# Expert tiles of a decoder layer: the down product as three products of rounded parts

**Profiler page.** How to read it: one execution, slowest core, us unless ns; L and a number is a source line. 1 busy time by engine, 2 the same in 40 slices (tenths; PEclk the granted TensorE clock), 3 DMA queues, 4 the chain that set the end, 5 groups by cost and what they waited for, 6 DMA issues and landing times. The chain is left out here.

```text
span 1612.2 us, 32910 instructions
## 1 busy us (share of the span) xinstructions
PE 1467.3 (91%) x8665; PEld 1183.1 (73%) x8666; DVE 1038.8 (64%) x3154; ACT 763.8 (47%) x2010; POOL 645.4 (40%) x834
## 2 busy tenths in 40 slices
PE   5999999999999999968999799997764999999997
PEld 4888888887878788746777677777763777777775
DVE  5777777777877777756888888887663233333222
ACT  3877777777777777743222323311332323323332
POOL 2111111111111111015888368863664555555553
PEclk9999999999999999989999999995556999999999
DMA  7444433333433343545111431104973555555652
GB/s 204 117 111 106 100 81 98 79 99 100 104 100 99 96 104 92 174 179 209 56 55 47 156 127 54 52 26 145 214 168 79 100 100 97 97 100 101 104 101 42
DMA packets 89729, 172.24 MB, mean 107 GB/s; under 512 B 26336, under 2 KB 26336, under 8 KB 88608
## 3 DMA queue, kind: packets, MB, share of 16 engines
q1 hardware_dynamic: 59840, 115.12, 27.0%
q0 software_dynamic: 18176, 35.80, 12.4%
q10 hardware_dynamic: 11616, 20.27, 4.2%
HBM read 78.10 MB, written 44.79 MB: 76 GB/s over the span
## 5 line engine op out<-in xcount | busy, mean ns | idle before, releaser
L1159 PE MATMUL ps_y<-pairs,taps 128*128 128x288 f32 x1280 | 311.6, 406 | 7.7 <-DVE prods L1293 4.5
L1159 PEld LDWEIGHTS ps_y<-pairs,taps 128*128 128x128 f32 x1280 | 242.7, 190 | 76.2 <-issue 9.4
L867 ACT ACTIVATE probs<-neg_scores,neg_max 128x256 f32<-128x256 f32 x512 | 255.3, 505 | 25.6 <-DVE neg_max L670 25.5
L670 DVE CUSTOM_DVE_ANT_0 neg_scores<-ps_scores,alibi 128x256 f32<-128x256 f32 x512 | 194.8, 418 | 88.9 <-PE ps_scores L536 60.7
L877 ACT ACTIVATE probs_t<-ps_probs_t 128x512 f32<-128x512 f32 x208 | 124.0, 596 | 127.4 <-PE ps_probs_t L547 127.4
L1641 POOL DMA_INDIRECT out<-y_row,back x72 | 113.2, 1572 | 170.4 <-DMA out<-y_row,back 137.2
L547 PE MATMUL ps_probs_t<-ident,probs 128*128 128x128 f32 x1024 | 157.1, 277 | 10.3 <-ACT probs L867 10.3
L418 POOL COPY inv_wide<-inv_sum 128x512 f32<-128x512 f32 x32 | 20.6, 673 | 319.2 <-DVE inv_sum L686 319.2
L2044 DVE TENSOR_TENSOR st_lo<-ps_x,st_hi 128x512 fp32r<-128x512 f32 x72 | 49.8, 692 | 145.9 <-ACT st_hi L1816 145.8
L1198 ACT ACTIVATE q_ring<-q_g 128x512 f32 (+1 forms) x64 | 40.2, 630 | 216.6 <-DVE ps_y L1286 204.8
L547 PEld LDWEIGHTS ps_probs_t<-ident,probs 128*128 128x128 f32 x1024 | 122.7, 142 | 24.5 <-ACT probs L867 9.8
(11 more groups left out here) (201 smaller groups left out, 3553.9 us busy)
## 6 DMA issues: line engine op xcount, KB each, us to landing
q_stack<-q_hi SPq DMA_DIRECT2D x128, 128.0 KB, 2.3
k_stack<-k_hi SPq DMA_DIRECT2D x128, 128.0 KB, 2.3
taps<-kernel_pad SPq DMA_DIRECT2D x64, 256.0 KB, 3.1
x_in<-in_x SPq DMA_DIRECT2D x16, 512.0 KB, 3.4
q_stack<-q_lo SPq DMA_DIRECT2D x64, 128.0 KB, 2.3
k_stack<-k_lo SPq DMA_DIRECT2D x64, 128.0 KB, 2.3
x_rows<-x_mid SPq DMA_DIRECT2D x16, 512.0 KB, 3.0
ctx_g<-in_ctx_t SPq DMA_DIRECT2D x2, 4096.0 KB, 12.3
```

Source lines behind the costliest of these rows:

```text
L670: last = dve.tensor_tensor_reduce(neg_scores[h % 2][:, tt, :], ps_scores[h % 2][:, tt, :], alibi[h % 2][:, P - P * tt:P - P * tt + T], -Q_ ...
L867: last = act.activation(probs[h % 2][:, tt, :], neg_scores[h % 2][:, tt, :], ACT.Exp, bias=neg_max[par][:, h, tt:tt + 1], scale=-1.0, accu ...
L1159: last = pe.matmul(ps_y[par][:, lc, :].rearrange("p (b q) -> p b q", b=GB)[:, :, 0:PAIRS], taps[r][:, block_cols:block_cols + P], pairs[r] ...
```

**Timings so far.**

| what | value |
|---|---|
| median of three runs | 1608.37 us |
| lowest and highest | 1607.4, 1611.5 us |
| span of the profiled execution | 1612.2 us |
| TensorE busy, share of the span | 1467.3 us, 91% |
| VectorE busy | 1038.8 us, 64% |
| ScalarE busy | 763.8 us, 47% |
| GpSimd busy | 645.4 us, 40% |

**Task.**

```python
inter = sum over e of where(m_e, x, 0) @ expert_gate_up[e]     # rows sorted by expert, 512 -> 2*256
h = inter[..., 1::2] * silu(inter[..., 0::2])
out_rows = sum over e of where(m_e, h, 0) @ expert_down[e]     # 256 -> 512
out = zeros.at[token_slots].add(out_rows * scores_sorted[:, None])
```

**Patch.** Down becomes three products per chunk: hidden high part with weights' high and low part, hidden low part with weights' high part. ACT makes the high parts by a copy to fp32r, DVE the low parts by a subtraction, for the hidden tile (128x256) and, in each tile anew, for the expert's down weights (128x1024). There is one buffer each for `down_hi` and `down_lo`. ACT's `weigh` moves to the step after. Twelve semaphores of the pair loads become six.

```diff
-            sbuf("ctx_g_rest", [P, T, EC], scope=last_of_all)
+            down_hi = sbuf("down_hi", [P, FC, E], F32R, scope=last_of_all)
...
+                down_lo = sb_in(tiling, "down_lo", [P, FC, E], F32R)
...
-                def down_rows(kk, r, e):
+                def down_rows(kk, r):
                     n = tile_no(kk, r)
-                    pe.wait_ge(ht_kept, n + 1 + KEPT_START)
+                    pe.wait_ge(ht_lo_kept, n + 1 + KEPT_START)
+                    pe.wait_ge(down_lo_kept, n + 1)
                     pe.wait_ge(y_ready, n + 1 - 2 + Y_START)
                     for c in range(FC):
-                        last = pe.matmul(ps_down[:, r % 2, :], hidden_t[r % 2][:, c, :],
-                                         w_down[:, ds(e, 1), c, :].rearrange("p o f -> p (o f)"),
-                                         start=(c == 0), stop=(c == FC - 1))
+                        for h_part, down_part in ((0, down_hi), (0, down_lo), (1, down_hi)):
+                            last = pe.matmul(ps_down[:, r % 2, :], hidden_t[r % 2][h_part][:, c, :], down_part[:, c, :],
+                                             start=(c == 0 and h_part == 0 and down_part is down_hi),
+                                             stop=(c == FC - 1 and h_part == 1))
                     last.then_inc(down_done, 1)
...
+                def split_down_hi(kk, r):          # ACT
+                    n = tile_no(kk, r)
+                    e = act.value_load(tile_expert_i[0:1, ds(n, 1)], min_val=0, max_val=NE - 1)
+                    act.wait_ge(down_done, n + DOWN_START)
+                    act.activation(down_hi[:], w_down[:, ds(e, 1), :, :].rearrange("p o c f -> p (o c) f"), ACT.Copy)\
+                       .then_inc(down_hi_kept, 1)
+
+                def keep_ht_hi(kk, r):             # ACT
+                    n = tile_no(kk, r)
+                    act.wait_ge(ht_done, n + 1)
+                    act.wait_ge(down_done, n + 1 - 2 + DOWN_START)
+                    act.activation(hidden_t[r % 2][0][:].rearrange("p c t -> p (c t)"), ps_ht[:, 0:FI], ACT.Copy)\
+                       .then_inc(ht_hi_kept, 1)
+
                 def tile_step(kk, r, last):        # ACT
+                    split_down_hi(kk, r)
+                    keep_ht_hi(kk, r)
+                    if not (first_round(kk) and r == 0):
+                        weigh(*((kk, r - 1) if r else (kk - 1, RING - 1)))
                     if exists(last, r, 2):
                         keep_st(*at(kk, r, 2))
                     if exists(last, r, 1):
                         silu_of(*at(kk, r, 1))
-                    weigh(kk, r)
...
-                def keep_ht(kk, r):                # DVE
+                def split_down_lo(kk, r):          # DVE
                     n = tile_no(kk, r)
-                    dve.wait_ge(ht_done, n + 1)
-                    dve.wait_ge(down_done, n + 1 - 2 + DOWN_START)
-                    dve.tensor_copy(hidden_t[r % 2][:].rearrange("p c t -> p (c t)"), ps_ht[:, 0:FI]).then_inc(ht_kept, 1)
+                    e = dve.value_load(tile_expert_i[0:1, ds(n, 1)], min_val=0, max_val=NE - 1)
+                    dve.wait_ge(down_hi_kept, n + 1)
+                    dve.tensor_tensor(down_lo[:], w_down[:, ds(e, 1), :, :].rearrange("p o c f -> p (o c) f"), down_hi[:],
+                                      ALU.subtract).then_inc(down_lo_kept, 1)
+
+                def keep_ht_lo(kk, r):             # DVE
+                    dve.wait_ge(ht_hi_kept, tile_no(kk, r) + 1)
+                    dve.tensor_tensor(hidden_t[r % 2][1][:].rearrange("p c t -> p (c t)"), ps_ht[:, 0:FI],
+                                      hidden_t[r % 2][0][:].rearrange("p c t -> p (c t)"), ALU.subtract)\
+                       .then_inc(ht_lo_kept, 1)
...
                 def tile_step(kk, r, last):        # DVE
+                    split_down_lo(kk, r)
+                    keep_ht_lo(kk, r)
                     if exists(last, r, 2):
                         keep_st_lo(*at(kk, r, 2))
-                    keep_ht(kk, r)
                     if exists(last, r, AHEAD + 1):
                         read_pairs(*at(kk, r, AHEAD + 1))
                     if exists(last, r, 1):
                         gated(*at(kk, r, 1))
```

More of the change, by code:

```diff
@@ L1398, in build_decoder @@
             with ExitStack() as tiling:
-                pair_row = [sb_in(tiling, f"pair_row{i}", [P, PAIR_ROW]) for i in range(RING)]
+                pair_row_ring = sb_in(tiling, "pair_row_ring", [P, RING, PAIR_ROW])
+                pair_row = [pair_row_ring[:, i, :] for i in range(RING)]
                 take = [sb_in(tiling, f"take{i}", [P, 1], U32) for i in range(RING)]
@@ L1403, in build_decoder @@
                 hidden = [sb_in(tiling, f"hidden{i}", [P, FI]) for i in range(2)]
-                hidden_t = [sb_in(tiling, f"hidden_t{i}", [P, FC, P]) for i in range(2)]
+                hidden_t = [[sb_in(tiling, f"hidden_t_{part}{i}", [P, FC, P], F32R) for part in ("hi", "lo")]
+                            for i in range(2)]
+                down_lo = sb_in(tiling, "down_lo", [P, FC, E], F32R)
             ps_x = psum("ps_x", [P, 2, E], scope)
@@ L1440, in build_decoder @@
             tiles_known = sem("tiles_known")
-            pair_load = [sem(f"pair_load{i}") for i in range(RING)]
+            pair_load = [sem(f"pair_load{i}") for i in range(ROW_BUFS)]
             take_ready = sem("take_ready")
@@ L1450, in build_decoder @@
             ht_done = sem("ht_done")
-            ht_kept = sem("ht_kept")
+            ht_hi_kept = sem("ht_hi_kept")
+            ht_lo_kept = sem("ht_lo_kept")
+            down_hi_kept = sem("down_hi_kept")
+            down_lo_kept = sem("down_lo_kept")
             down_done = sem("down_done")
@@ L1566, in load_pairs @@
                         wait_apart(sp, y_ready, n + 1 - RING + Y_START, passed)
-                        wait_apart(sp, pair_load[r], kk * 16, passed)
+                    if not (first_round(kk) and r < ROW_BUFS):
+                        wait_apart(sp, pair_load[r % ROW_BUFS], row_turn(kk, r) * 16, passed)
                     first = sp.value_load(tile_row_i[0:1, ds(n, 1)], min_val=0, max_val=TABLE_ROWS - P)
-                    sp.dma_start(pair_row[r][:], row_table[ds(first, P), :]).then_inc(pair_load[r], 16)
+                    sp.dma_start(pair_row[r], row_table[ds(first, P), :]).then_inc(pair_load[r % ROW_BUFS], 16)
                 tile_steps(sp, load_pairs)
@@ L1737, in h_transposes @@
                     pe.wait_ge(hidden_ready, n + 1 + HIDDEN_START)
-                    pe.wait_ge(ht_kept, n + KEPT_START)
+                    pe.wait_ge(ht_lo_kept, n + KEPT_START)
                     for c in range(FC):
@@ L1742, in h_transposes @@
                     last.then_inc(ht_done, 1)
-                def down_rows(kk, r, e):
+                def down_rows(kk, r):
                     n = tile_no(kk, r)
-                    pe.wait_ge(ht_kept, n + 1 + KEPT_START)
+                    pe.wait_ge(ht_lo_kept, n + 1 + KEPT_START)
+                    pe.wait_ge(down_lo_kept, n + 1)
                     pe.wait_ge(y_ready, n + 1 - 2 + Y_START)
                     for c in range(FC):
-                        last = pe.matmul(ps_down[:, r % 2, :], hidden_t[r % 2][:, c, :],
-                                         w_down[:, ds(e, 1), c, :].rearrange("p o f -> p (o f)"),
-                                         start=(c == 0), stop=(c == FC - 1))
+                        for h_part, down_part in ((0, down_hi), (0, down_lo), (1, down_hi)):
+                            last = pe.matmul(ps_down[:, r % 2, :], hidden_t[r % 2][h_part][:, c, :], down_part[:, c, :],
+                                             start=(c == 0 and h_part == 0 and down_part is down_hi),
+                                             stop=(c == FC - 1 and h_part == 1))
                     last.then_inc(down_done, 1)
                 def tile_step(kk, r, last):
-                    e = expert(kk, r)
                     if exists(last, r, 1):
@@ L1764, in tile_step @@
                         gate_and_up(*at(kk, r, 1), e_next)
-                    down_rows(kk, r, e)
-                pe.wait_ge(w_down_load, 16 * NE)
+                    down_rows(kk, r)
                 for half in range(2):
@@ L1831, in weigh @@
                     act.activation(y_row[r % BUFS][:], ps_down[:, r % 2, :], ACT.Copy,
-                                   scale=pair_row[r][:, SCORE:SCORE + 1]).then_inc(y_ready, 1)
+                                   scale=pair_row_ring[:, r, SCORE:SCORE + 1]).then_inc(y_ready, 1)
+                def split_down_hi(kk, r):
[10 more added lines that the diff above has]
+                       .then_inc(ht_hi_kept, 1)
                 def tile_step(kk, r, last):
+                    split_down_hi(kk, r)
+                    keep_ht_hi(kk, r)
+                    if not (first_round(kk) and r == 0):
+                        weigh(*((kk, r - 1) if r else (kk - 1, RING - 1)))
```

(19 more changed lines are left out.)

**Estimate beforehand.** The prediction took TensorE to bound the expert tiles: 1608.4 us, less 24 us from 72 shorter tiles, plus 1.5 us once at the last tile, gives about 1586 us, range 1579 to 1600 us.

**After the run.** The edit saved 1.3% of the run time.

The kernel got faster. The ratio to the kernel before is 0.987, 95% interval 0.9847 to 0.9892.

The account below looks back on a forecast made before the run.

Parts of the forecast that it names:

- TensorE sets the pace: Expert tiles: TensorE works without a break, a tile taking it 5.12 us between two starts of down.
- Six products at 0.23 us: Down in each expert tile: six rounded products, 1.38 us, in place of the float32 down's 1.71 us.
- The tile falls by 0.33 us: Expert tiles on TensorE: 5.12 us shrinks to about 4.79 us, 24 us over 72 tiles.
- The new loop: Single-buffered down weights' parts: down, ACT's high part, DVE's low part, DVE's hidden part, next down; 4.5 us, hidden under 4.79 us.
- The hand-overs: Between the engines in the loop over the down weights' parts: about 0.4 us in all, an estimate.
- The end: Last tile: no gate and up to hide the loop, costing about 1.5 us once.
- The way to the slower side: Loop in expert tiles longer than summed: 5.4 us per tile, about 1628 us; slower by over 0.3% given 0.08.

**Why the prediction was right, and which terms were off.**

The main cause of the outcome: TensorE sets the pace in the expert tiles, and six products of rounded parts take 1.39 us where two float32 products took 1.71 us, so that a steady tile, of which there are about 70 in the 72, fell from 5.12 us to 4.83 us. (The two times of down are taken from the start of down to the start of what follows it.) With the products alone put back to float32, and all the rest of the change kept, the tile was 5.12 us and the time 0.31% above the kernel before instead of 1.3% below it.

Point by point:

- TensorE sets the pace, before and after. Right: it is busy 100.00 of 100 us (1,300 to 1,400 us) in both kernels.
- Six products at 0.23 us come to 1.38 us. Right: 1.39 us. The Trainium skill, page "FP8 and Floating Point Precision", section "TensorE Precision Notes", says that true float32 is four passes through the array, high and low parts each with each. The trace agrees in part: a float32 product of 512 columns took 1.71 / 2 = 0.855 us, which is 3.7 times the 0.23 us of a rounded product. The change leaves out low with low, and 0.32 of down's 1.71 us was saved, 19% and not a quarter.
- The tile falls by 0.33 us, 24 us in all. A little too much: over the 69 steps from the first down to the 70th the mean fell from 5.13 to 4.82 us, 20.9 us together. Down gave its 0.32 us, but gate and up take 2.87 us in the later tiles where they took 2.84 us. The work added to ACT and DVE beside them is not the cause of that: with the weights split in the first tile only they also took 2.87 us, and with down put back to float32 and all the added work kept they took 2.83 us. In the first nine steps after the change the tile was 4.78 to 4.81 us, as forecast, with 2.83 us of gate and up. What makes the 0.03 us in the tiles behind them stays open.
- The new loop (down, ACT's split of the weights, DVE's split, DVE's part of the hidden tile, next down) is about 4.5 us and stays hidden, with 0.3 to 0.5 us to spare. Right: in the kernel after, its steps are 1.39 us until TensorE goes on from down, 0.29 us to ACT's start, 1.20 us to DVE's, 1.14 us to DVE's hidden part and 0.47 us until down could start again, 4.49 us beside a tile of 4.83 us. The hand-overs were put at 0.4 us without a row behind that figure; the trace gives 0.39 us, so this hit owes something to luck. That the loop is hidden is shown by the kernel that splits the weights in the first tile only: its steady tile was 4.83 us too, and its ratio 0.985 beside 0.987. Where the loop binds it is 0.1 us longer: with gate and up cut by 0.92 us, the tile stopped at 4.59 us, as six products that start after a wait took 1.49 us instead of 1.39 us. The margin is thus 0.24 us, about 5% of the tile.
- The end, without gate and up as cover, costs 1.5 us once. A little too small: the last down came 4.59 us after the one ahead of it instead of 2.69 us, 1.9 us. The 1.5 us came without a working; the forecast's own loop of 4.5 us less those 2.69 us gives 1.8 us.
- The way to the slower side was a loop longer than summed. It did not come about: even where the loop binds, its 4.59 us is under TensorE's 4.83 us.

The sum came to 1586 us on a median before of 1608.4 us, 22 us less; the comparison shows 1609.93 to 1590.0 us, 20 us less. Its interval is 17 to 25 us, so that the times alone do not show a miss; the traces do. The terms that were mis-sized are that of the tile, 0.33 us where 0.29 to 0.30 us was measured, and that of the end, 1.5 us where it was 1.9 us; both made the forecast gain too large, by some 3 us together.

**What to carry to other kernels.**

Where one engine runs without a break, sum its instructions by the distance between starts, not by their durations, and price the change there; work added to other engines cost nothing in the steady tiles here, as the loop that it closes is shorter than that engine's own turn, and 1.9 us at the last tile, where nothing covers it. A loop over a single buffer is summed with its hand-overs, and its distance from the pace is the margin left: here the change brought the tile from 5.12 to 4.83 us over a loop that takes 4.59 us where it binds, so that a cut of TensorE's work by 0.92 us per tile gave only 0.24 us. Whoever wants more must first shorten that loop: with the same cut and the weights split in the first tile only, the tile went to 3.91 us and the time 3.3% further down.

**What was not expected of the hardware.**

A product that starts after TensorE has waited has the next one 0.34 us behind it, in place of 0.23 us (1576.60 to 1576.94 us in the last tiles after the change), so a tile that waits once pays 0.1 us on top of the wait (six products take 1.49 us instead of 1.39 us). A wait is not the only place for it: the first gate-and-up product behind the transposes has the next one 0.32 us behind it with no wait (1400.30 to 1400.62 us). The hand-overs in the loop were uneven: from the moment at which TensorE went on from down to ACT's start on the weights 0.29 us, from ACT's end to DVE's start 0.14 us, from DVE's end to TensorE's next down 0.05 us.
